# Attention on x minus its mean: the first layernorm's 1/sigma moves to the bias step, and u is formed ahead of the sum of squares

## The chip, the cores and the metric

The kernel runs as one program on the 8 cores of one Trainium2 chip. Each core takes 2048 of the 16384 rows of x and computes them from end to end; the cores exchange nothing. The metric is the device time of the slowest core in microseconds (us), and less is better.

## The reference

`x` is [4, 4096, 2048] in float32. Two layers follow one another, each `x = x + layernorm(f(layernorm(x)))`:

```python
def _layernorm(x, axis=-1, eps=1e-5):
    m = jnp.mean(x, axis=axis, keepdims=True)
    v = jnp.var(x, axis=axis, keepdims=True)
    return (x - m) / jnp.sqrt(v + eps)
# f of the first layer: the "attention" is a matrix of decays, upper triangular
out = jnp.einsum('bes,st->bet', x, Wr + Wc)     # Wr[i,j] = w0[i]*dv0**(j-i), Wc[i,j] = w1[j]*dv1**(j-i), j >= i
out = out + bias.astype(x.dtype)
# f of the second layer: a gated FFN with 2:4 sparsity, I = 8192
h = silu(x @ w_gate) * (x @ w_up)
h_sparse = _sparsify_2to4(h)                    # of each 4 neighbours the 2 largest stay
return h_sparse @ w_down
```

A product with Wr is a running sum with decay of `u * w0`; a product with Wc is a running sum with decay of `u`, times w1 afterwards. Both are linear in u = layernorm(x).

## The kernel before, in words

A core's 2048 rows are 16 row tiles of 128 rows (i = 0 to 15), four of which make a group g. The first layer is work of VectorE (DVE) and ScalarE (ACT) alone. For each row tile it is cut into steps, whose names stand in L60:

- on ACT: **F1** (L717 to 722) sums x (L706) and forms minus the mean, nmx (L721). **F2** (L723 to 732) sums the squares of x minus the mean (L708), then Ln (L726), Exp (L729: rx = 1/sigma) and bx = nmx * rx (L731). **F3** (L733 to 739) writes u = x * rx + bx in bf16 (L738). There is one buffer u, so F3 also waits until the row tile before has been through SC1.
- on DVE (L583 to 629): **C0** S0 = u * w0 (L590); **SC0** the first scan (L596); **SC1** the second scan, of u (L602); **MW** times w1 (L609); **MB** plus the bias (L613); **TT** S0 + S1 with the sum over the row (L617).
- then **R2** on ACT (mean and sigma of that, L740 to 749), **YY** on DVE (x + layernorm, L624), **V1** and **V2** on ACT (the layernorm ahead of the FFN, L750 to 768; V2 writes vst, L767), **TR** on TensorE (PE; 16 transposes, L503) and **CV** on ACT (two copies into vT, L781). CV and the FFN's activation are on ACT as well.

The gate and up products of the FFN run on PE in 256 slots (q): each is 32 matmuls of 128x512, gate (L523) and up (L526) in turn, 64 units of four slots. After each slot ACT takes Silu (L794) and DVE the product h (L639); after four slots DVE masks (L643 to 663). Block 1 (slots 0 to 19) works on group 0 alone, block 2 (20 to 59) on groups 0 and 1, later blocks on more. The first slot needs the transposes of row tiles 0 to 3; the steps of row tiles 4 to 15 are put between the slots. PE itself runs the transposes of a row tile in program order between two slots, so a late V2 holds PE up even where the data is needed much later. The last third is the down product (L546).

Which step stands in which slot of ACT, DVE and PE is found by a planner at build time (`plan`, L71 to 143): a list schedule with a fixed duration for each step (`US`, L64) and the conditions in `ready`. Semaphores make sure of the order whatever the real durations are.

The input x of a row tile lies in one of four buffers (three from row tile 4 on). SP stores y of a row tile after YY (L329) and loads the next x into the buffer (L324) when V2 is done and the store has landed. GpSimd (POOL) loads the weights with a cast (L448); the first loads are paced by the counter of the attention steps, `s_att`. The counters are `s_f` (four a row tile, from F1 and F2), `s_u` (u is there), `s_att` (six a row tile), `s_r2`, `s_y`, `s_v`, `s_vst`.

Of the kernel before, what the change touches and what calls it, by code (L numbers as in the profile page):

```python
# [7 lines left out]
F32 = mybir.dt.float32  # L8
BF16 = mybir.dt.bfloat16
U16 = mybir.dt.uint16  # L10
AF = mybir.ActivationFunctionType
ALU = mybir.AluOpType
# [7 lines left out]
NT = R // 128  # L20
# [37 lines left out]


C0, SC0, SC1, MW, MB, TT, YY, F1, F2, F3, R2, V1, V2, CV, TR = range(15)  # L60
CHAIN = [C0, SC0, SC1, MW, MB, TT]
ACTS = [CV, R2, V1, V2, F3, F2, F1]

US = {C0: 2.4, SC0: 4.5, SC1: 4.5, MW: 2.4, MB: 2.4, TT: 2.5, YY: 2.7, F1: 2.6, F2: 3.3,  # L64
# [5 lines left out]
def plan():  # L70

    vec, sca, ten = ([[] for _ in range(NSLOT)] for _ in range(3))
    end, x_in, chunk, silu, hmul = {}, {i: 10.0 + 4.0 * i for i in range(4)}, {}, {}, {}
    nxt = [0] * 15

    def at(i, k):
        return 0.0 if i < 0 else end.get((i, k), 1e9)

    def ready(i, k):
        return {F1: max(x_in.get(i, 1e9), at(i - 1, F2)), F2: at(i, F1),
                F3: max(at(i, F2), at(i - 1, SC1)), R2: at(i, TT), V1: at(i, YY),
                V2: max(at(i, V1), at(i - 1, TR)), CV: at(i, TR),
                TR: max(at(i, V2), at(i - 1, CV)),
                C0: max(at(i, F3), at(i - 1, TT)),
                SC0: max(at(i, C0), at(i - 1, YY) if i == NG else 0.0),
                SC1: max(at(i, SC0), at(i - 1, YY)), MW: at(i, SC1), MB: at(i, MW),
                TT: at(i, MB), YY: at(i, R2)}[k]

    def give(table, q, i, k, t):
        end[i, k] = t + US[k]
        nxt[k] += 1
        table[q].append((i, k))
        return end[i, k]

    tp = ta = tv = 0.0
    qp = qa = qv = 0
    while nxt[CV] < NT:
        t = min(tp, ta, tv)  # L100
        if t == tp:
            g, sp = UNITS[qp // 4]
            free = qp < 3 or hmul.get(qp - 3, 1e9) <= t
            has_v = at(4 * g + 3, CV) <= t
            i = nxt[TR]
            if i < NT and ready(i, TR) + (LATE if qp else 0.5) <= t and (free or not has_v):
                tp = give(ten, qp, i, TR, t)
            elif free and has_v:
                tp = chunk[qp] = t + CHUNK
                qp += 1  # L110
            else:
                tp += 0.1
        elif t == ta:
            todo = [k for k in ACTS if nxt[k] < NT and ready(nxt[k], k) + (1.0 if qp else 0.5) <= t]
            if chunk.get(qa, 1e9) <= t and (qa < 2 or hmul.get(qa - 2, 1e9) <= t):
                ta = silu[qa] = t + SILU
                qa += 1
            elif todo:
                i, k = nxt[todo[0]], todo[0]
                ta = give(sca, qa, i, k, t)  # L120
                if k == V2 and i in X_NEXT:
                    x_in[X_NEXT[i]] = max(ta, at(i, YY) + LOAD) + LOAD
            else:
                ta += 0.1
        else:
            n = sum(nxt[k] for k in CHAIN)
            if silu.get(qv, 1e9) <= t:
                tv = hmul[qv] = t + HMUL
                qv += 1
                tv += MASK if qv % 4 == 0 else 0.0  # L130
            elif nxt[YY] < NT and ready(nxt[YY], YY) + 0.2 <= t:
                tv = give(vec, qv, nxt[YY], YY, t)
            elif n < 6 * NT and ready(n // 6, CHAIN[n % 6]) + 0.1 <= t:
                tv = give(vec, qv, n // 6, CHAIN[n % 6], t)
            else:
                tv += 0.1
    return vec, sca, ten
# [30 lines left out]
def build_core():  # L168
# [16 lines left out]
    with st:  # L185
        A = nc.alloc_sbuf_tensor
# [7 lines left out]
        nmx = A("nmx", [128, NT], F32).ap()  # L194
        qx = A("qx", [128, NT], F32).ap()
        lx = A("lx", [128, NT], F32).ap()
        rx = A("rx", [128, NT], F32).ap()
        bx = A("bx", [128, NT], F32).ap()
        la = A("la", [128, NT], F32).ap()
        ra = A("ra", [128, NT], F32).ap()  # L200
        ncs = A("ncs", [128, NT], F32).ap()
# [23 lines left out]
        S0 = AA("S0", D, F32, R1 + 16384)  # L225
        S1 = AA("S1", D, F32, R1 + 24576)
# [3 lines left out]
        bb = AA("bb_s", D, BF16, R1 + 49152)  # L230
# [345 lines left out]
        def _(v):  # L576
# [5 lines left out]
            def attn(i, step):  # L582
# [16 lines left out]
                elif step == SC1:  # L599
                    if i:  # L600
                        v.wait_ge(s_y, 2 * i - 1)
                    v.tensor_tensor_scan(S1[:, :], dvc[:, 1:2].broadcast_to([128, D]),  # L602
                                         u_[:, :], 0.0, ALU.mult,
                                         ALU.add).then_inc(s_att, 1)
                elif step == MW:
                    if i == 0:
                        v.wait_ge(d_cg, 32)
                    v.wait_ge(s_att, a0 + 3)
                    v.tensor_tensor(S1[:, :], S1[:, :], w1b[:, :],  # L609
                                    ALU.mult).then_inc(s_att, 1)  # L610
                elif step == MB:
                    v.wait_ge(s_att, a0 + 4)
                    v.tensor_tensor(S1[:, :], S1[:, :], bb[:, :],  # L613
                                    ALU.add).then_inc(s_att, 1)
                elif step == TT:
                    v.wait_ge(s_att, a0 + 5)
                    v.scalar_tensor_tensor(S1[:, :], S0[:, :], 1.0, S1[:, :],  # L617
                                           ALU.mult, ALU.add,
                                           accum_out=sa[:, i:i + 1]).then_inc(s_att, 1)
                elif step == YY:  # L620

                    v.wait_ge(s_r2, 3 * (i + 1))
                    xy = xt[x_buf(i)][:, :]
                    v.scalar_tensor_tensor(xy, S1[:, :], ra[:, i:i + 1], xy,  # L624
                                           ALU.mult, ALU.add,
                                           accum_out=sy[:, i:i + 1]).then_inc(s_y, 1)
                    v.tensor_tensor(ncs[:, i:i + 1], nma[:, i:i + 1],
                                    ra[:, i:i + 1], ALU.mult).then_inc(s_y, 1)
# [68 lines left out]
        def _(s):  # L697
# [15 lines left out]
            def attn(i, step):  # L713
                c = slice(i, i + 1)
                x = xt[x_buf(i)][:, :]
                f0, r0, v0 = 4 * i, 3 * i, 4 * i
                if step == F1:  # L717
                    s.wait_ge(d_x[x_buf(i)],
                              16 * sum(x_buf(j) == x_buf(i) for j in range(i + 1)))
# [3 lines left out]
                elif step == F2:  # L723
# [3 lines left out]
                                 scale=1.0 / D).then_inc(s_f, 1)  # L727
                    s.wait_ge(s_f, f0 + 2)
                    s.activation(rx[:, c], lx[:, c], AF.Exp, scale=-0.5).then_inc(s_f, 1)  # L729
                    s.wait_ge(s_f, f0 + 3)  # L730
                    s.activation(bx[:, c], nmx[:, c], AF.Copy,  # L731
                                 scale=rx[:, c]).then_inc(s_f, 1)
                elif step == F3:  # L733
                    s.wait_ge(s_f, f0 + 4)
                    if i:

                        s.wait_ge(s_att, 6 * (i - 1) + 3)
                    s.activation(u_[:, :], x, AF.Identity, bias=bx[:, c],  # L738
                                 scale=rx[:, c]).then_inc(s_u, 1)
                elif step == R2:  # L740
                    s.wait_ge(s_att, 6 * (i + 1))
                    s.activation(nma[:, c], sa[:, c], AF.Copy,
# [140 lines left out]
```

## Time and profile before

| | us |
|---|---|
| median of 3 timed runs | 2812.84 |
| lowest, highest | 2812.65, 2813.61 |
| span of the profiled execution (slowest core, core 5) | 2811.5 |
| spans of the 8 cores | 2806.7 to 2811.5 |

The time of the profiled execution itself is not listed apart from its span; the median of the timed runs is 1.3 us above this span, which is what lies around the first and last instruction. PE is busy for 95% of the span, DVE for 34%, ACT for 20%. The granted clock is between 0.997 and 0.998 on all cores, and both dies are alike (2808.9 and 2808.8 us). The rows below are read in two ways: a row of the timeline gives start, duration, engine and line, and in brackets the idle time of the engine ahead of it with what ended it; the difference of two starts gives what a step costs its engine, gaps included.

### The profile page before, as it was taken

How to read it: one execution, taken by the hardware profiler on the slowest of the kernel's cores; microseconds unless marked ns; L12 is line 12 of the kernel's file. 1: busy time of each engine (PE TensorE's matmuls, PEld its weight loads, DVE VectorE, ACT ScalarE, POOL GpSimd, SP SyncE). 2: the span in 40 equal slices, each digit the busy share in tenths (PEclk: the TensorE clock that was granted, in tenths of full speed). 3: DMA queues.
4: the chain of work that ended last, by engine and by line, in shares of the span. 5: the costliest groups of instructions: out<-in, count | busy, mean ns of one | idle time of the engine just before them, and what ended most of it. 6: DMA issues, size and time to landing. Idle time of an engine off the chain costs nothing.

```text
span 2811.5 us, 30966 instructions; the slowest of 8 cores (2806.7 to 2811.5 us)
## 1 busy us (share of the span) xinstructions
PE 2675.2 (95%) x12544; PEld 1220.5 (43%) x12544; DVE 944.6 (34%) x1058; ACT 573.6 (20%) x814; POOL 161.7 (6%) x310
## 2 busy tenths in 40 slices
PE   0299999999999999999999999999999999999997
PEld 0144444444444444444444444444444444444443
DVE  6888988323232323232332323231002002002002
ACT  5787776200000000000000000000002001001002
POOL 1011000100000001100000000000000000000000
PEclk9999999999999999999999999999999999999999
DMA  9699765655676587982633625437558557556632
GB/s 179 147 191 203 159 156 122 123 92 84 113 110 95 81 143 126 134 133 47 113 60 68 107 49 84 75 113 252 208 228 289 192 213 265 216 209 248 231 150 90
DMA packets 76669, 414.68 MB, mean 147 GB/s; under 512 B 8432, under 2 KB 8432, under 8 KB 60272
## 3 DMA queue, kind: packets, MB, share of 16 engines
q0 software_dynamic: 44064, 176.70, 39.1%
q1 hardware_dynamic: 32464, 235.98, 22.9%
q8 instruction: 102, 1.67, 0.2%
q14 instruction: 39, 0.32, 0.0%
HBM read 489.72 MB, written 100.66 MB: 210 GB/s over the span
## 4 chain that ended last, share of the span: by engine, by line
PE 88%; ACT 4%; DVE 3%; DMA 2%; issue 2%; ACTq 0%; SPq 0%; DVEq 0%
PE ps L546 31%; PE ps L523 28%; PE ps L526 28%; DMA xt<-x 2%; ACT junk L708 1%; DVE S L602 1%; ACT junk L706 1%; DMA dvb<-dv 0%; DMA yd<-xt 0%; DVE xt L624 0%; DVE S L590 0%; DVE S L613 0%; DVE S L609 0%; ACT u L738 0%; ACT vst L767 0%
## 5 line engine op out<-in xcount | busy, mean ns | idle before, releaser
L523 PE MATMUL ps<-vT,wpk 128*128 128x512 bf16 x4096 | 1555.1, 380 | 2.9 <-ACT vT L781 2.9
L526 PE MATMUL ps<-vT,wpk 128*128 128x512 bf16 x4096 | 1555.1, 380 | 0.0
L546 PE MATMUL ps<-wdb,hsb 128*128 128x512 bf16 x4096 | 884.2, 379 | 0.0
L523 PEld LDWEIGHTS ps<-vT,wpk 128*128 128x128 bf16 x4096 | 401.4, 98 | 486.6 <-issue 6.3
L526 PEld LDWEIGHTS ps<-vT,wpk 128*128 128x128 bf16 x4096 | 401.3, 98 | 483.4 <-issue 3.0
L546 PEld LDWEIGHTS ps<-wdb,hsb 128*128 128x128 bf16 x4096 | 400.8, 98 | 483.3
L639 DVE TENSOR_TENSOR h<-sg,ps 128x512 bf16<-128x512 f32 x256 | 175.6, 686 | 986.0 <-ACT sg L794 983.7
L794 ACT ACTIVATE sg<-ps 128x512 f32<-128x512 f32 x256 | 152.4, 596 | 1305.2 <-PE ps L526 1304.8
L840 DVE BATCH_NORM_STATS2 st6z<-zb 128x6 f32<-128x512 f32 x64 | 43.2, 690 | 688.5 <-ACT zb L822 688.4
L448 POOL DMA_DIRECT2D wpk<-gu x208 | 110.4, 536 | 1636.8 <-PE ps L526 1554.5
L822 ACT COPY zb<-ps 128x512 f32<-128x512 f32 x64 | 37.0, 583 | 712.0 <-PE ps L546 712.0
L503 PE MATMUL ps<-eye_s,vst 128*128 128x128 bf16 x256 | 20.1, 242 | 117.4 <-ACT vst L767 117.4
L660 DVE TENSOR_TENSOR habs<-habs,t 128x2048 bf16<-128x2048 bf16 x64 | 78.4, 1225 | 7.0 <-DVE t L657 0.5
L663 DVE TENSOR_TENSOR h<-h,habs 128x2048 bf16<-128x2048 bf16 x64 | 78.4, 1225 | 6.7
L596 DVE TENSOR_TENSOR_SCAN S<-dvc,S 128x2048 f32<-128x2048 f32 x16 | 70.8, 4424 | 1.6
L503 PEld LDWEIGHTS ps<-eye_s,vst 128*128 128x128 bf16 x256 | 18.2, 109 | 121.2 <-issue 118.7
L602 DVE TENSOR_TENSOR_SCAN S<-dvc,u 128x2048 f32<-128x2048 f32 x16 | 70.7, 4416 | 0.2
L692 DVE SCALAR_TENSOR_TENSOR zb<-zb,rz,yb 128x1024 f32<-128x1024 f32 x32 | 39.6, 1280 | 81.8 <-DMA yb<-yd 81.8
L812 ACT ACTIVATE zb<-zb,nbz 128x1024 f32<-128x1024 f32 x32 | 35.6, 1140 | 86.3 <-DVE zb L692 86.0
L484 POOL DMA_DIRECT2D out<-zb x15 | 8.0, 536 | 744.7 <-ACT zb L812 744.7
L643 DVE TENSOR_SCALAR habs<-h 128x2048 uint16<-128x2048 uint16 x64 | 44.5, 695 | 7.1 <-DVE h L639 0.5
L649 DVE TENSOR_TENSOR mx<-habs 128x1024 bf16<-128x1024 bf16 x64 | 44.3, 693 | 6.7
(56 smaller groups left out, 731.5 us busy)
## 6 DMA issues: line engine op xcount, KB each, us to landing
wdb<-wdc SPq DMA_DIRECT2D x64, 2048.0 KB, 8.6
wpk<-gu POOLq DMA_DIRECT2D x208, 512.0 KB, 13.0
hsd<-h SPq DMA_DIRECT2D x64, 512.0 KB, 8.2
wdc<-wd POOLq DMA_DIRECT2D x64, 512.0 KB, 22.1
hsb<-hsd SPq DMA_DIRECT2D x32, 1024.0 KB, 11.0
xt<-x SPq DMA_DIRECT2D x16, 1024.0 KB, 12.7
yd<-xt SPq DMA_DIRECT2D x16, 1024.0 KB, 9.6
yb<-yd POOLq DMA_DIRECT2D x16, 1024.0 KB, 19.8
```

The lines of the kernel that those rows point to most:

```text
L448: p.dma_start(out=wpk[BUF[n]][:, q * HB:(q + 1) * HB], in_=gu_d[c, :, q * HB:(q + 1) * HB]).then_inc(d_wg[BUF[n]], 16)
L523: t.matmul(gp[q % 3], wp[:, 256 * k:256 * k + 128], mv, start=(k == 0), stop=(k == KT - 1), skip_group_check=True)
L526: mm = t.matmul(pp[q % 3], wp[:, 256 * k + 128:256 * k + 256], mv, start=(k == 0), stop=(k == KT - 1), skip_group_check=True)
L546: mm = t.matmul(z, hsb[sc][:, c * G + rt * 128:c * G + rt * 128 + 128], wdb[n % NWB][:, c * HD + q * 512:c * HD + q * 512 + 512], start=(s ...
L596: v.tensor_tensor_scan(S0[:, :], dvc[:, 0:1].broadcast_to([128, D]), S0[:, :], 0.0, ALU.mult, ALU.add).then_inc(s_att, 1)
L602: v.tensor_tensor_scan(S1[:, :], dvc[:, 1:2].broadcast_to([128, D]), u_[:, :], 0.0, ALU.mult, ALU.add).then_inc(s_att, 1)
L639: v.tensor_tensor(hb[:, r * G:(r + 1) * G], sg[q % 2][:, :], pp[q % 3], ALU.mult).then_inc(s_h, 1)
L643: v.tensor_scalar(habs.bitcast(U16)[:, :], hb.bitcast(U16)[:, :], 0x7FFF, None, ALU.bitwise_and).then_inc(s_msk, 1)
L649: v.tensor_tensor(mxv, hv[:, :, 0, :], hv[:, :, 1, :], ALU.max)
L660: v.tensor_tensor(h3, h3, t1[:, :].unsqueeze(1).broadcast_to([128, 4, G]), ALU.is_ge).then_inc(s_msk, 1)
L663: v.tensor_tensor(hb[:, :], hb[:, :], habs[:, :], ALU.mult).then_inc(s_hs, 1)
L794: s.activation(sg[q % 2][:, :], gp[q % 3], AF.Silu).then_inc(s_silu, 1)
```

## The change

The first layernorm's division by sigma is taken out of u. Now u = x - mean, in bf16, and needs only nmx. Since everything up to the bias is linear in u, 1/sigma (rx) is applied where the bias is added: S1 = (S1 + S0) * rx + bias, with the sum over the row taken there. So TT becomes a plain addition ahead of MB, and MB becomes a scalar_tensor_tensor with the per-partition scalar rx and an accumulated sum. The instruction that formed bx goes, 16 small ACT instructions in all. F3 depends on F1 instead of F2, and the planner is told so.

```diff
-CHAIN = [C0, SC0, SC1, MW, MB, TT]
+CHAIN = [C0, SC0, SC1, MW, TT, MB]
...
-                F3: max(at(i, F2), at(i - 1, SC1)), R2: at(i, TT), V1: at(i, YY),
+                F3: max(at(i, F1), at(i - 1, SC1)), R2: at(i, MB), V1: at(i, YY),
...
-                SC1: max(at(i, SC0), at(i - 1, YY)), MW: at(i, SC1), MB: at(i, MW),
-                TT: at(i, MB), YY: at(i, R2)}[k]
+                SC1: max(at(i, SC0), at(i - 1, YY)), MW: at(i, SC1), TT: at(i, MW),
+                MB: max(at(i, TT), at(i, F2)), YY: at(i, R2)}[k]
...
+                elif step == TT:
+                    v.wait_ge(s_att, a0 + 4)
+                    v.tensor_tensor(S1[:, :], S1[:, :], S0[:, :],
+                                    ALU.add).then_inc(s_att, 1)
                 elif step == MB:
-                    v.wait_ge(s_att, a0 + 4)
-                    v.tensor_tensor(S1[:, :], S1[:, :], bb[:, :],
-                                    ALU.add).then_inc(s_att, 1)
-                elif step == TT:
+
                     v.wait_ge(s_att, a0 + 5)
-                    v.scalar_tensor_tensor(S1[:, :], S0[:, :], 1.0, S1[:, :],
+                    v.wait_ge(s_f, 3 * i + 3)
+                    v.scalar_tensor_tensor(S1[:, :], S1[:, :], rx[:, i:i + 1], bb[:, :],
                                            ALU.mult, ALU.add,
                                            accum_out=sa[:, i:i + 1]).then_inc(s_att, 1)
...
-                f0, r0, v0 = 4 * i, 3 * i, 4 * i
+                f0, r0, v0 = 3 * i, 3 * i, 4 * i
...
-                    s.wait_ge(s_f, f0 + 3)
-                    s.activation(bx[:, c], nmx[:, c], AF.Copy,
-                                 scale=rx[:, c]).then_inc(s_f, 1)
                 elif step == F3:
-                    s.wait_ge(s_f, f0 + 4)
+                    s.wait_ge(s_f, f0 + 1)
                     if i:
 
                         s.wait_ge(s_att, 6 * (i - 1) + 3)
-                    s.activation(u_[:, :], x, AF.Identity, bias=bx[:, c],
-                                 scale=rx[:, c]).then_inc(s_u, 1)
+                    s.activation(u_[:, :], x, AF.Identity,
+                                 bias=nmx[:, c]).then_inc(s_u, 1)
```

What it moves, in three places. The first is ACT at the very start of the program, row tile 0 (x in xt_43) and the start of row tile 1 (xt_44). Before:

```order
L706 ACTIVATE junk,sx<-xt_43 128x2048
L721 ACTIVATE nmx<-sx 128x1
L708 ACTIVATE junk,qx<-xt_43,nmx 128x2048
L726 ACTIVATE lx<-qx,cpk_s 128x1
L729 ACTIVATE rx<-lx 128x1
L731 ACTIVATE bx<-nmx,rx 128x1
L738 ACTIVATE u<-xt_43,bx,rx 128x2048
L706 ACTIVATE junk,sx<-xt_44 128x2048
```

And with the change (the lines of the changed file are off by one or two):

```order
L707 ACTIVATE junk,sx<-xt_43 128x2048
L722 ACTIVATE nmx<-sx 128x1
L736 ACTIVATE u<-xt_43,nmx 128x2048
L709 ACTIVATE junk,qx<-xt_43,nmx 128x2048
L727 ACTIVATE lx<-qx,cpk_s 128x1
L730 ACTIVATE rx<-lx 128x1
L707 ACTIVATE junk,sx<-xt_44 128x2048
```

The u of row tile 0 stands four instructions further up, and bx is gone. In the same stretch F3 of row tile 1 moves ahead of F2 of row tile 2, and R2 of row tile 0 ahead of F2 of row tile 3; from there on the order of ACT's steps is as it was.

The second place is DVE in row tile 0, behind the two scans. Before:

```order
L602 SCALAR_TENSOR_TENSOR S_46<-dvc,u 128x2048
L609 TENSOR_TENSOR S_46<-S_46,w1b_s 128x2048
L613 TENSOR_TENSOR S_46<-S_46,bb_s 128x2048
L617 SCALAR_TENSOR_TENSOR S_46,sa<-S_45,S_46 128x2048
L590 TENSOR_TENSOR S_45<-u,w0b_s 128x2048
```

And with the change:

```order
L601 SCALAR_TENSOR_TENSOR S_46<-dvc,u 128x2048
L608 TENSOR_TENSOR S_46<-S_46,w1b_s 128x2048
L612 TENSOR_TENSOR S_46<-S_46,S_45 128x2048
L618 SCALAR_TENSOR_TENSOR S_46,sa<-S_46,rx,bb_s 128x2048
L589 TENSOR_TENSOR S_45<-u,w0b_s 128x2048
```

The number of DVE instructions is the same; the two middle ones change their kind and places (here and in all 16 row tiles, also where a slot lies between them).

The third place is ACT shortly before PE's first slot: F2 of row tile 5, then CV of row tile 2 and R2 of row tile 3. Before:

```order
L708 ACTIVATE junk,qx<-xt_44,nmx 128x2048
L726 ACTIVATE lx<-qx,cpk_s 128x1
L729 ACTIVATE rx<-lx 128x1
L731 ACTIVATE bx<-nmx,rx 128x1
L781 COPY vT<-ps 128x8x128 x2
L742 ACTIVATE nma<-sa 128x1
L708 ACTIVATE junk,qa<-S_46,nma 128x2048
```

And with the change:

```order
L709 ACTIVATE junk,qx<-xt_44,nmx 128x2048
L727 ACTIVATE lx<-qx,cpk_s 128x1
L730 ACTIVATE rx<-lx 128x1
L779 COPY vT<-ps 128x8x128 x2
L740 ACTIVATE nma<-sa 128x1
L709 ACTIVATE junk,qa<-S_46,nma 128x2048
```

Only bx has gone here. In all later slots the planner puts every step of ACT and PE where it stood; on DVE only TT and MB change places.

## Rows read from the trace of the kernel before

**Rows 1.** The page, busy time of each engine over the whole span.

```profile
PE 2675.2 (95%) x12544; PEld 1220.5 (43%) x12544; DVE 944.6 (34%) x1058; ACT 573.6 (20%) x814; POOL 161.7 (6%) x310
```

**Rows 2.** Stretch 0:130, core 5: us, PE, PEld, DVE, ACT, POOL, PEclk, DMA, GB/s.

```profile
0.00:130.00 130.00, 11.78 (x75) 8.12 (x76) 100.82 (x50) 88.10 (x122) 11.44 (x25) 1.00 0.83 174
```

**Rows 3.** Timeline of core 5, row tile 0: squares, u, first instruction on u.

```profile
17.59 2.00 ACT L708 ACTIVATE junk<-xt,nmx 128x2048 bf16<-128x2048 f32 x1
...
20.85 2.09 ACT L738 ACTIVATE u<-xt,bx,rx 128x2048 bf16<-128x2048 f32 x1
...
23.05 2.29 DVE L590 TENSOR_TENSOR S<-u,w0b_s 128x2048 f32<-128x2048 bf16 x1 [8.88 <-ACT u L738]
```

**Rows 4.** Timeline of core 5, from R2 of row tile 2 to the first slot.

```profile
89.08 0.20 ACT L749 ACTIVATE ra<-la 128x1 f32<-128x1 f32 x1
90.04 2.33 DVE L624 SCALAR_TENSOR_TENSOR xt<-S,ra,xt 128x2048 f32<-128x2048 f32 x1
...
92.47 0.20 ACT L752 ACTIVATE nmy<-sy 128x1 f32<-128x1 f32 x1 [3.19 <-DVE ncs L627]
...
110.48 2.35 DVE L624 SCALAR_TENSOR_TENSOR xt<-S,ra,xt 128x2048 f32<-128x2048 f32 x1 [3.97 <-ACT ra L749]
...
125.67 0.59 PE L523 MATMUL ps<-vT,wpk 128*128 128x512 bf16 x1 [2.89 <-ACT vT L781]
```

**Rows 5.** Timeline of core 5 on ACT: what follows rx (with bx), and ra (without).

```profile
104.93 0.20 ACT L729 ACTIVATE rx<-lx 128x1 f32<-128x1 f32 x1
...
105.43 0.99 ACT L781 COPY vT<-ps 128x1024 bf16<-128x1024 bf16 x1
...
157.15 0.20 ACT L749 ACTIVATE ra<-la 128x1 f32<-128x1 f32 x1
157.37 1.28 ACT L794 ACT_TABLE_LOAD   x1
...
270.20 0.20 ACT L729 ACTIVATE rx<-lx 128x1 f32<-128x1 f32 x1
...
270.81 1.28 ACT L794 ACT_TABLE_LOAD   x1
...
296.65 0.20 ACT L749 ACTIVATE ra<-la 128x1 f32<-128x1 f32 x1
296.79 1.91 ACT L706 ACTIVATE junk<-xt 128x2048 bf16<-128x2048 f32 x1
```

**Rows 6.** DVE by line and shape, core 5, 0 to 126 us.

```profile
L602 DVE TENSOR_TENSOR_SCAN S<-dvc,u 128x2048 f32<-128x2048 f32 x5 | 22.1, 4415 | 0.1
...
L613 DVE TENSOR_TENSOR S<-S,bb_s 128x2048 f32<-128x2048 f32 x5 | 11.5, 2292 | 0.5
...
L624 DVE SCALAR_TENSOR_TENSOR xt<-S,ra,xt 128x2048 f32<-128x2048 f32 x4 | 9.3, 2334 | 4.0 <-ACT ra L749 4.0
```

**Rows 7.** Timeline of core 5, later: ACT behind slot 8, F1 of row tile 10, transposes.

```profile
191.91 1.28 ACT L794 ACT_TABLE_LOAD   x1 [0.90 <-PE ps L526]
...
257.97 1.91 ACT L706 ACTIVATE junk<-xt 128x2048 bf16<-128x2048 f32 x1 [6.59 <-DMA xt<-x]
...
314.86 1.05 PE L503 MATMUL ps<-eye_s,vst 128*128 128x128 bf16 x16 [2.10 <-ACT vst L767]
...
409.01 1.06 PE L503 MATMUL ps<-eye_s,vst 128*128 128x128 bf16 x16
```

**Rows 8.** Busy time by stretch, core 5, just behind the transposes at 314.86.

```profile
315.70:319.20 3.50, 3.50 (x13) 1.36 (x11) 3.40 (x4) 1.78 (x2) 0.00 (x0) 0.52 0.84 132
```

**Rows 9.** Timeline of core 0, the same two transposes.

```profile
313.47 0.72 PE L503 MATMUL ps<-eye_s,vst 128*128 128x128 bf16 x10 [0.94 <-ACT vst L767]
...
407.57 1.05 PE L503 MATMUL ps<-eye_s,vst 128*128 128x128 bf16 x16 [1.48 <-ACT vst L767]
```

**Rows 10.** Timeline of core 1: the first instruction on u and the first slot.

```profile
20.99 2.29 DVE L590 TENSOR_TENSOR S<-u,w0b_s 128x2048 f32<-128x2048 bf16 x1 [8.88 <-ACT u L738]
...
123.62 0.59 PE L523 MATMUL ps<-vT,wpk 128*128 128x512 bf16 x1 [2.90 <-ACT vT L781]
```

More of the change, by code:

```diff
@@ L82, in ready @@
         return {F1: max(x_in.get(i, 1e9), at(i - 1, F2)), F2: at(i, F1),
-                F3: max(at(i, F2), at(i - 1, SC1)), R2: at(i, TT), V1: at(i, YY),
+                F3: max(at(i, F1), at(i - 1, SC1)), R2: at(i, MB), V1: at(i, YY),
                 V2: max(at(i, V1), at(i - 1, TR)), CV: at(i, TR),
                 TR: max(at(i, V2), at(i - 1, CV)),
-                C0: max(at(i, F3), at(i - 1, TT)),
+                C0: max(at(i, F3), at(i - 1, MB)),
                 SC0: max(at(i, C0), at(i - 1, YY) if i == NG else 0.0),
-                SC1: max(at(i, SC0), at(i - 1, YY)), MW: at(i, SC1), MB: at(i, MW),
-                TT: at(i, MB), YY: at(i, R2)}[k]
+                SC1: max(at(i, SC0), at(i - 1, YY)), MW: at(i, SC1), TT: at(i, MW),
+                MB: max(at(i, TT), at(i, F2)), YY: at(i, R2)}[k]
     def give(table, q, i, k, t):
@@ L197, in build_core @@
         rx = A("rx", [128, NT], F32).ap()
-        bx = A("bx", [128, NT], F32).ap()
         la = A("la", [128, NT], F32).ap()
```

## The prediction

> **What bounds the kernel now.** I read the page first, then busy time by stretch, then the timeline of the slowest core, then TensorE's waits. On the page TensorE (PE) is busy for 95% of the span, VectorE (DVE) for 34%, ScalarE (ACT) for 20% [rows 1], so a change on DVE and ACT seems to touch nothing. By stretch it is otherwise: in the first 130 us PE works 11.78 us, DVE 100.82 and ACT 88.10 [rows 2]. PE's first slot starts at 125.67 [rows 4], and it cannot start before the attention of four row tiles is done. From there on PE is almost gapless, so each us by which that start moves moves the end.
>
> Inside the head the bound passes between two engines. ACT writes the first u from 20.85 on; DVE starts on it at 23.05 after 8.88 us of waiting [rows 3]. Then DVE runs without a wait through C0, SC0, YY, SC1, MW, MB, TT of row tiles 0 to 2 up to YY of row tile 2 at 90.04. From 92.47 the path lies on ACT: V1, F1, V2, F3, F2, CV, R2 without a gap, for which DVE waits 3.97 us at 110.48; then YY, V1, F1, V2, F2, CV, and PE waits for that CV until 125.67 [rows 4].
>
> Later PE stands still twice more: transposes of row tile 9, 2.10 us on core 5 [rows 7] and 0.94 on core 0 [rows 9]; transposes of row tile 12, 1.48 us on core 0 [rows 9], no wait on core 5 [rows 7]. Both times V2 was late. Core 5 has no second wait because it lost time before: behind its 2.10 us of idle PE's granted clock was 0.52 of full for 3.5 us, which is the 1.2 GHz level [rows 8], and at half the pace that costs 1.7 us. Core 0 lost less there and waited more later.
>
> **The change, part by part: the head (core 5).**
> - F3 of row tile 0 goes ahead of F2. It starts where the squares start now, at 17.59 instead of 20.85: 3.26 us. No row shows Identity with a bias and no scale operand on this shape. Bounds: 1.91 (plain Copy with sum, [rows 5]) and 2.09 (as now); I take 2.00, the Square with only a bias from the same tile [rows 3]. DVE starts 3.26 + 0.09 = 3.35 earlier.
> - TT as a plain addition: 2.29, like every DVE instruction with two tensors here [rows 6]: 0. MB as scalar_tensor_tensor with rx per partition, sum and a bf16 second tensor: no row has all of it. Nearest is YY with 2.33 [rows 6], against 2.29 of the old MB; I take +0.04. Lower bound 2.29; upper bound 4.42, the scan, the slowest DVE instruction with a per-partition operand [rows 6]. Three of them lie between DVE's start and YY of row tile 2: +0.12. The accumulator's read only changes its owner.
> - bx goes. Behind rx with bx the next large instruction starts 0.50 later (104.93 to 105.43), or 0.61 where a table load follows (270.20 to 270.81); behind ra, which has no such follower, 0.14 (296.65 to 296.79) and 0.22 (157.15 to 157.37) [rows 5]. So 0.36 and 0.39 a piece. On the ACT part of the path lie F2 of row tiles 5 and 6: 0.72; and u of row tile 4: 0.09.
> - The other F1, F2 and F3 are covered by DVE. Closest is R2 of row tile 2: ra starts at 89.08, YY at 90.04 [rows 4]. It moves with DVE and gains bx of row tile 4 besides. MB's new wait for rx is free: squares to rx take 3.26 - 0.36 and start 2.0 later than now, at 19.6, so rx of row tile 0 is there by about 22.5; C0, both scans, MW and TT put MB at about 36 [rows 3, 6]. On DVE only C0 of the next row tile is queued behind it.
>
> Head: 3.35 - 0.12 + 0.72 + 0.09 = 4.04. The first slot moves from 125.67 to 121.63.
>
> **Behind the head.** The chain that makes V2 of row tiles 9 and 12 late starts at slot 8, the last Silu for which ACT waited for PE (191.91, [rows 7]); from there ACT and DVE are behind PE. On it lie: bx of row tiles 8 and 9 (2 x 0.39) less one MB (0.04) up to V2 of row tile 7, which frees the buffer for x of row tile 10. ACT waits for that load 6.59 us, until 257.97 [rows 7]. So 0.74 arrives there if the transfer takes what it took. Then bx of 10 and 11 (0.39 + 0.36), u of 11 (0.09), one MB (-0.04): V2 of row tile 9 comes 1.54 earlier. Then bx of 12, 13, 14 (0.39 + 2 x 0.36), u of 12 (0.09), three MB (-0.12): V2 of row tile 12 comes 2.62 earlier. PE can take no more of it than it waits: on core 0 0.94 + 1.48 = 2.42. On core 5 the first wait falls to 0.56, about what core 0 survived at full clock (0.94), so the half-rate stretch should go as well, and the bound becomes V2 of row tile 12, as on core 0. I take 2.4 for both.
>
> Sum: 4.04 + 2.4 = 6.4 us. From the span 2811.5 that makes 2805.1. The median of the runs lies 1.3 above the span, and the same parts stand in each execution, so 2812.84 - 6.4 = 2806.4. That is 0.23%. About 0.2%, 5.6 us, is what a measurement of this kernel can tell from no change, so the forecast lies just past it: the head alone (4.0) would not.
>
> **What is late next.** The first slot still waits for the CV of row tile 3, with ACT's chain ahead of it; PE will still wait at row tile 12, and a little at 9 on some cores.
>
> **The rivals.**
> 1. The x loads do not come along. In the head the DMA engines are busy for 0.83 of the time [rows 2], mostly with weight loads, which are only partly paced by DVE. If x of row tile 4 arrived at its old time, its F1 would start up to 3.2 late, which is what DVE has moved (3.35 - 0.12). The cover in front of YY of row tile 2 is 0.96 less the 0.3 from ra to YY, plus bx and u (0.45) [rows 4, 5], 1.1 in all, so 2.1 would be lost: 2808.5. The same at row tile 10 would take 0.7. The Trainium skill, DMA: Bandwidth & Descriptors, section "Issuing engines are not separate DMA queues", says that transfers started by different engines run on the same 16 DMA engines and interleave; by that rule nothing protects SP's loads from POOL's. Against it: on core 1 the first u came 2.06 earlier (20.99 against 23.05) and the first slot 2.05 earlier (123.62 against 125.67) [rows 3, 4, 10]; the whole loop of stores and loads came along.
> 2. Only the head gains. ACT's and DVE's chain behind slot 8 may be tied to PE or to a transfer in a place that I took for free; the transfer for row tile 10 must only take 0.7 longer to eat that term. Then 4.0 to 5.3: 2807.5 to 2808.8.
> 3. Nothing. The Trainium skill, Perfetto Trace Analysis, section "Identifying the Most-Contended Engine", says to find the most-contended engine by occupancy and to work on that one first. As a mechanism here: work of engines at 34% and 20% is hidden behind one at 95% [rows 1], and the time stays 2812.8. Against it stand the 118 us without PE work in the first 130 [rows 2] and DVE's 8.88 us of waiting for u [rows 3].
> 4. Slower: the new MB. Eight lie on the path (three in the head, five behind). At 0.04 each they cost 0.3. If float32 times a per-partition scalar plus bf16 with a sum ran at the scan's 4.42, each would cost 2.13, together 17 against the 6.7 of gains (6.4 with the 0.3 put back): 10 us slower, 2823. It decides from 0.84 a piece (6.7 / 8). For it: no row shows this mix. Against it: bf16 operands, per-partition scalars and sums stand in rows of 2.29 to 2.33 each by itself [rows 3, 6].
>
> **How the numbers follow.** The forecast's own case, head and tail both gained, 0.60; its spread is 2805.2 to 2807.3 (u at 1.91, MB at 2.29 on one side; one transfer some tenths longer on the other). Rival 2 0.22, rival 1 0.11, rival 3 0.03, rival 4 0.04. The range goes from 2805.0 to 2808.9: it leaves out rivals 3 and 4 and the ends of the others. Faster by over 0.2% means below 2807.2: most of the first case and a little of rival 2, 0.57. Within 0.2%: the rest of it, most of rivals 1 and 2, and rival 3, 0.39. Slower by over 0.2%: 0.04, rival 4. That the change does not do what it says can be left out: u stands ahead of the squares in the order of ACT's instructions.
>
> **What the profile of the changed kernel would show.** Core 5 or another late core: the u instruction at 2.00; the MB with the sum at 2.33 and no idle time for rx ahead of it; DVE gapless from its first instruction on u up to YY of row tile 2; from that first instruction to the first slot 101.9 us (now 125.67 - 23.05 = 102.6, less 0.72 and 0.09, plus 0.12). PE's first slot near 121.6 on late cores and 119.6 on early ones. Idle ahead of the transposes of row tile 9 below 0.6, of row tile 12 below 1.4, and no stretch at half clock between. It would be wrong if F1 of row tile 4 showed idle time for its x, if YY of row tile 2 waited for ra, or if PE found a new wait, on weights or on another row tile's V2.

## The result, and the profile after

| | us |
|---|---|
| changed kernel, median of 17 runs | 2807.71 |
| kernel before, median of 17 runs beside it | 2813.22 |
| ratio, with its 95% interval | 0.9981 [0.9973, 0.9990] |
| span of the profiled execution (slowest core, core 3) | 2805.9 (before 2811.5) |
| mean span of the 8 cores | 2804.1 (before 2809.0) |

In 6 of the changed kernel's 17 runs and 3 of the other's the cores of one die or both ran at a lower granted clock, as in some runs of every kernel here, so the ratio and every median from here on are formed from the other runs (2807.25 and 2812.94 in this comparison, three runs of eight for u5_later), and the rows of u5_later are from cores at the full clock.

The change saves 5.7 us by these medians and 5.5 by those of all runs, where 6.4 was forecast: 2807.7 (or 2807.25) against 2806.4, inside the range of 2805.0 to 2808.9. The interval of the ratio holds 0.998, so the runs can't tell on which side of the bound of 0.2% the saving lies.

The head of the changed kernel. The timeline of core 3, row tile 0, from F1 to the new MB (start, duration, engine, line; in brackets the idle time of the engine ahead, and what ended it):

```profile
15.07 1.91 ACT L707 ACTIVATE junk<-xt 128x2048 bf16<-128x2048 f32 x1
...
17.45 2.00 ACT L736 ACTIVATE u<-xt,nmx 128x2048 bf16<-128x2048 f32 x1
19.36 1.99 ACT L709 ACTIVATE junk<-xt,nmx 128x2048 bf16<-128x2048 f32 x1
19.56 2.29 DVE L589 TENSOR_TENSOR S<-u,w0b_s 128x2048 f32<-128x2048 bf16 x1 [5.48 <-ACT u L736]
...
33.19 2.29 DVE L612 TENSOR_TENSOR S<-S,S 128x2048 f32<-128x2048 f32 x1
...
35.67 2.35 DVE L618 SCALAR_TENSOR_TENSOR S<-S,rx,bb_s 128x2048 f32<-128x2048 f32 x1 [0.18 <-DVE S L612]
```

u is now the first large instruction behind the row sum, and takes 2.00 us; DVE waits 5.48 us for it, where it waited 8.88 [rows 3]. From the start of F1 to DVE's first instruction on u it is 4.49 us, and it was 7.90 (15.15 to 23.05 on core 5). The new MB takes 2.35 and has 0.18 of idle time ahead of it. rx had been there since 22.1: the time is not a wait for it.

The same core later, up to PE's first slot:

```profile
113.63 1.91 ACT L707 ACTIVATE junk<-xt 128x2048 bf16<-128x2048 f32 x1 [0.74 <-DMA xt<-x]
...
120.53 1.91 ACT L779 COPY vT<-ps 128x1024 bf16<-128x1024 bf16 x2
...
122.58 0.59 PE L522 MATMUL ps<-vT,wpk 128*128 128x512 bf16 x1 [2.51 <-ACT vT L779]
```

The slot starts at 122.58; before it was 125.67 on the core of rows 4. F1 of row tile 6 stands in the middle of the path of ACT, and waits 0.74 for its x, a wait that no core had in the profiled execution before. On core 4 it is F1 of row tile 5:

```profile
94.00 1.91 ACT L707 ACTIVATE junk<-xt 128x2048 bf16<-128x2048 f32 x1 [0.65 <-DMA xt<-x]
```

Behind the head, on core 3, F1 of row tile 10 and the transposes of row tiles 9 and 12, to be held against rows 7 and 9:

```profile
254.30 1.91 ACT L707 ACTIVATE junk<-xt 128x2048 bf16<-128x2048 f32 x1 [6.65 <-DMA xt<-x]
...
310.38 0.83 PE L502 MATMUL ps<-eye_s,vst 128*128 128x128 bf16 x12 [1.35 <-ACT vst L765]
...
403.35 1.05 PE L502 MATMUL ps<-eye_s,vst 128*128 128x128 bf16 x16 [0.35 <-ACT vst L765]
```

And busy time by stretch just behind the first of them (us, PE, PEld, DVE, ACT, POOL, granted clock, DMA, GB/s):

```profile
311.40:314.90 3.50, 3.50 (x18) 1.57 (x16) 3.40 (x4) 1.60 (x2) 0.00 (x0) 1.00 0.89 178
```

No stretch at 0.52 follows any more [rows 8], on any core. The wait at row tile 12 has nearly gone; the one at row tile 9 costs 0.4 to 1.5 us on the eight cores (a wait at a transpose is counted here and below by the pace of the matmuls, 0.22 us from start to start, which makes it 0.16 longer than the idle time in the bracket).

**Where the time is, over all cores.** Single cores mislead here, since two things differ from core to core and from run to run in every kernel: when F1 of row tile 0 starts (13.1 to 15.6 us in these two executions), and how long PE's first matmuls come 0.43 us apart instead of 0.215, the pace of 1.2 instead of 2.4 GHz. Compare cores 0 and 2 of the changed kernel from 124 to 126 us, 8 matmuls against 6 (the clock column shows 1.00 for both, but the trace's clock records begin only at 125.1 on core 0 and at 127.0 on core 2, where the spacing changes; ahead of them the spacing shows the pace):

```profile
124.00:126.00 2.00, 2.00 (x8) 0.83 (x7) 1.90 (x3) 0.91 (x3) 0.00 (x0) 1.00 0.00 0
...
124.00:126.00 2.00, 2.00 (x6) 0.73 (x5) 1.90 (x3) 1.03 (x2) 0.00 (x0) 1.00 0.00 0
```

That slow start lasts 2.3 to 5.8 us, half of which is lost. With it subtracted, everything from the end of the copies of row tile 3 to the last matmul is 2662.9 to 2663.1 us in every kernel here, plus PE's waits at transposes, plus what a lowered clock costs: half the length of a stretch at half clock, and 3/16 of one at 0.8125 (the last section shows such stretches). So the table below, my own sums from the timelines, means over the 8 cores of one profiled execution each, splits the span: A from F1 of row tile 0 to DVE's first instruction on u; B from there to YY of row tile 2; C from there to the end of the copies of row tile 3; D from there to the last matmul less the slow start; W is what of D is waiting at transposes, K what is a lowered clock.

```
kernel            A     B      C      D        W     K
before           7.89  67.00  35.49  2666.17  2.82  0.42
changed          4.49  67.37  35.13  2664.26  1.32  0
bx_kept          4.49  67.37  35.45  2666.66  3.32  0.44
u_late           7.21  67.37  34.62  2664.04  0.63  0.40
one_wait         4.49  67.30  34.61  2663.48  0.17  0.19
w_later          4.49  67.37  34.62  2664.09  1.11  0
tr_late          4.49  67.37  34.92  2663.52  0     0.65
before_tr_late   7.90  67.01  35.68  2662.93  0     0
both             4.49  67.34  34.87  2662.88  0     0
all_three        4.49  67.31  34.61  2662.94  0     0
f_later          4.49  67.30  32.71  2664.37  1.22  0.21
u5_later         4.49  67.30  29.20  2662.93  0     0     (cores 4 to 7)
```

From before to the changed kernel: A -3.40, B +0.37, C -0.36, D -1.91, in all -5.3. F1 of row tile 0 happened to start 0.31 later, and the slow start cost 0.08 more, which gives the -4.9 of the mean span.

### The profile page after: what moved, and what is told of

It reads as the page before. It is cut to its first block, busy times and chain, and to the rows that moved or that the text cites. A ratio compares the mean times of both kernels' runs of the same rounds, so it can differ in the third digit from the quotient of the medians.

```text
span 2805.9 us, 30950 instructions; the slowest of 8 cores (2802.6 to 2805.9 us)
## 1 busy us (share of the span) xinstructions
PE 2673.1 (95%) x12544; PEld 1220.0 (43%) x12544; DVE 945.6 (34%) x1058; ACT 567.9 (20%) x798; POOL 162.0 (6%) x310
## 4 chain that ended last, share of the span: by engine, by line
PE 87%; ACT 4%; DVE 3%; issue 3%; DMA 2%; ACTq 0%; DVEq 0%; SPq 0%
PE ps L545 31%; PE ps L522 28%; PE ps L525 28%; ACT junk L709 1%; DMA xt<-x 1%; DVE S L601 1%; ACT junk L707 1%; DVE S L612 1%; DVE S L608 1%; DMA yd<-xt 0%; DMA dvb<-dv 0%; ACT sg L792 0%; DVE S L589 0%; ACT L727 0%; DVE S L595 0%
```

## The experiments

My theory after the result: the head gains what was forecast for u and bx; it gives back 0.12 a piece for the new MB, of which half is the price of its second wait, and 0.5 for x loads that come late because DVE's faster start lets the paced weight loads go earlier too; the rest of the gain is only idle time of PE at row tiles 9 and 12. Rivals: bx on its own is free; the earlier u brings nothing that the x loads don't take away; the MB's cost is its arithmetic; the gap at the tail is limited by x transfers. Each kernel is the changed one with the edit shown, except where it says otherwise. The kernel before, run beside them, had medians between 2811.9 and 2812.9, so differences of some tenths between experiments are read from the distances in the traces, of one profiled execution each.

**bx_kept.** The small instruction behind rx is put back (its result unused), with its semaphore count.

```diff
                     s.activation(rx[:, c], lx[:, c], AF.Exp, scale=-0.5).then_inc(s_f, 1)
+                    s.wait_ge(s_f, f0 + 3)
+                    s.activation(bx[:, c], nmx[:, c], AF.Copy,
+                                 scale=rx[:, c]).then_inc(s_f, 1)
```

> The changed kernel with the bx instruction put back behind rx (its result is used by nobody). Theory: each bx costs ACT 0.36 to 0.39 us, and two lie on the way to the first slot, about five between the first slot and V2 of row tile 12. From the first instruction on u to the end of the copies ahead of the first slot 102.5 becomes about 103.2 (median of the cores), from there to the last matmul 2666.0 becomes about 2667.7, the time about 2.3 us longer than that of the changed kernel (2810.0). Rival: ACT has time to spare there and bx was covered; then both distances and the time stay within 0.3 us.

Measured: 2809.76, ratio 0.9986 [0.9974, 0.9998], 2.5 us above the changed kernel. Its timeline, core 4, behind F2 of row tile 5, and PE at row tile 12 on the same core:

```profile
102.54 0.20 ACT L731 ACTIVATE rx<-lx 128x1 f32<-128x1 f32 x1
102.84 0.29 ACT L733 ACTIVATE bx<-nmx,rx 128x1 f32<-128x1 f32 x1
103.04 1.91 ACT L783 COPY vT<-ps 128x1024 bf16<-128x1024 bf16 x2
...
404.92 1.05 PE L503 MATMUL ps<-eye_s,vst 128*128 128x128 bf16 x16 [1.68 <-ACT vst L769]
```

With bx it is 0.50 from rx to the next large instruction, as before [rows 5]; without, 0.11 (101.78 to 101.89 on core 3 of the changed kernel). On cores without a wait for x, C is 35.38 with two bx and 34.60 without: 0.39 a piece. D is 2.4 larger, and with that no smaller than before the change. So the small instruction of 0.29 us, 16 times in all, is the whole gain behind the head, and 0.8 in it.

**u_late.** The planner again puts F3 behind F2, and nothing else.

```diff
-                F3: max(at(i, F1), at(i - 1, SC1)), R2: at(i, MB), V1: at(i, YY),
+                F3: max(at(i, F2), at(i - 1, SC1)), R2: at(i, MB), V1: at(i, YY),
```

> The changed kernel with u formed behind the sum of squares again (planner rule only; bx stays away, 1/sigma stays in the bias step). Theory: only the start of DVE moves; from the start of F1 to the first DVE instruction on u 4.49 becomes 7.4 (2.9 later, F2 without bx), everything behind it keeps its distance, the time rises by 2.9 to about 2810.6. Rival (x loads against weight loads): part of the early start was given back because x of row tiles 4 to 6 came late; then the idle time of ACT ahead of those F1 vanishes on all cores, the distance to the first slot falls from 102.5 to 101.9 and the time rises by only 2.3 to 2.5.

Measured: 2809.36, ratio 0.9990 [0.9966, 1.0014]. DVE's first instruction on u, core 4:

```profile
23.18 2.29 DVE L589 TENSOR_TENSOR S<-u,w0b_s 128x2048 f32<-128x2048 bf16 x1 [8.20 <-ACT u L736]
```

A is 2.72 larger (2.9 was expected), yet the median only 2.1: C falls to 34.62, since the waits for x all but vanish (0.29 on one core). Between these two executions the rival was right: the earlier u is worth 2.7, and the x loads take 0.5 of it. The other traces show that this share is not fixed. With the early u and the weight loads paced as in the changed kernel, F1 of a row tile from 4 to 6 waits for its x (by over 0.15 us) on 18 of 48 cores: six in the changed kernel, none in one_wait, one to four in bx_kept, tr_late, both and f_later. The late head is not free of it either, with 3 of 24 cores. This is core 6 of before_tr_late, which has the head of the kernel before:

```profile
95.31 1.91 ACT L706 ACTIVATE junk<-xt 128x2048 bf16<-128x2048 f32 x1 [0.87 <-DMA xt<-x]
```

So an early u makes the wait more frequent, and the 0.5 in the mean of C is the largest share that any of these executions shows.

**one_wait.** From row tile 2 on, F2 stands ahead of F3 in ACT's order. F3 may then wait for rx, which costs it nothing, and MB, which depends on u through the scans, needs no wait for rx of its own.

```diff
-                    v.wait_ge(s_f, 3 * i + 3)
+                    if i < 2:
+                        v.wait_ge(s_f, 3 * i + 3)
...
-                    s.wait_ge(s_f, f0 + 1)
+                    s.wait_ge(s_f, f0 + (3 if i >= 2 else 1))
```

> The changed kernel, MB without its wait for rx from row tile 2 on (F3 waits for rx instead, which the order of ACT's steps makes free, so that u implies rx). Theory: the second wait costs DVE about 0.08 us at each MB (0.17 of idle ahead of it where one wait shows about 0.10); one of the eight MBs on the path ahead of the first slot and five behind it lose it: distances shorter by 0.1 and by 0.4, the time by 0.4 to 0.5. Rival: the gap comes from the instruction with a per-partition operand behind an instruction that writes the same tile; then nothing changes.

Measured: 2805.89, ratio 0.9973 [0.9962, 0.9985]. DVE of core 5 in row tile 3, where MB has one wait:

```profile
96.75 2.29 DVE L612 TENSOR_TENSOR S<-S,S 128x2048 f32<-128x2048 f32 x1
99.15 2.35 DVE L619 SCALAR_TENSOR_TENSOR S<-S,rx,bb_s 128x2048 f32<-128x2048 f32 x1
```

From the end of TT (96.75 + 2.29 = 99.04) to MB it is 0.11, and 0.18 or 0.17 with two waits, both long satisfied. The rival, that the gap comes from the instruction itself, is out: it is the same instruction. B falls by 0.07, with one MB in it that lost its wait. So a new MB costs 0.06 in duration (2.35 against 2.29) and 0.07 in its second wait. This execution had no waits for x, which the edit does not explain, and W fell by 1.15 where 0.4 was expected behind the first slot; so its gain of 1.4 over the changed kernel isn't the wait's alone.

**tr_late and before_tr_late.** The planner takes the transposes 8 us behind V2 instead of 5, in the changed kernel and in the one before.

```diff
-LATE = 5.0
+LATE = 8.0
```

> The changed kernel with the transposes of row tiles 5, 9, 10, 11 one slot later and of 12 two slots later (LATE = 8 in the planner). Theory: PE's remaining idle time behind the first slot (0.4 to 1.5 at row tile 9, 0.4 at row tile 12) is only due to V2 being late by program order; the waits vanish, from the first slot to the last matmul 2666.0 becomes 2664.8 or less, the time falls by 1.0 to 1.5 to about 2806.4. Rival: vst has one buffer, so the next V2 waits for the later transposes and the wait comes back at another row tile; then the distance stays within 0.5.

> The kernel before with the transposes of row tiles 5 and 9 to 12 one or two slots later (LATE = 8). Theory: the part of the change's gain behind the first slot (2668.06 to 2666.23, mean of the cores, first slot to last matmul) is nothing but less idle time of PE at row tiles 9 and 12. If the later transposes hide it already, the distance here falls to about 2664.9 and the time by 3.1 to about 2810.1, and what is left between this kernel and the changed one with the same edit (2805.8) is the head alone, 3.4 to 4.3 us. Rival: in the kernel before V2 is later by another 1.5 to 2.6, so some of the wait comes back and the distance stays above 2666.

Measured: 2805.80, ratio 0.9972 [0.9961, 0.9984], and 2809.20, ratio 0.9969 [0.9933, 1.0006]. The transposes of row tiles 9 and 12 in tr_late, core 0:

```profile
315.64 1.06 PE L502 MATMUL ps<-eye_s,vst 128*128 128x128 bf16 x16
...
415.01 1.06 PE L502 MATMUL ps<-eye_s,vst 128*128 128x128 bf16 x16
```

No bracket, on any core of either kernel. D less K falls to 2662.9 in both, and the difference between the two medians is 3.4, close to that of their heads (A, B and C together 3.8 apart). That settles the tail: all that the change gained there was waiting at two transposes, and one number in the planner takes all of it in the kernel before as well.

**w_later.** The paced weight loads of the head wait for attention steps further on.

```diff
-                    p.wait_ge(s_att, 3 * (m - 1))
+                    p.wait_ge(s_att, 3 * m + 3 if m < 7 else 24)
```

> The changed kernel with the weight loads 2 to 8 paced later in the head (load m waits for 3m + 3 attention steps, at most 24, instead of 3m - 3). Theory: the idle time of ACT ahead of F1 of row tiles 4 to 6 (0.3 to 0.9 us on five of eight cores) comes from weight loads that share the DMA engines; with fewer of them under way it vanishes on all cores and the copies ahead of the first slot end 101.97 behind the first instruction on u everywhere (mean now 102.49), the time falls by up to 0.5. Rival: the loads that are put off now meet x of row tile 6 or the first slots, and an idle time of 0.5 or more appears there or PE waits for weights.

Measured: 2806.64, ratio 0.9964 [0.9930, 0.9999]. F1 of row tile 6 on core 3, which waited 0.74:

```profile
111.44 1.89 ACT L707 ACTIVATE junk<-xt 128x2048 bf16<-128x2048 f32 x1
```

None of F1 of row tiles 4 to 6 waits on any core, and from DVE's first instruction on u to the end of the copies it is 101.97 to 102.04 on all eight, where it was 101.97 to 102.96. One execution without these waits would prove little, since one_wait had none either; but all_three and u5_later, which hold the weight loads back as well, have none, which makes 0 of 24 cores against the 18 of 48. So the x waits come from the weight loads beside them. What the pacing does not reach is x of row tile 8: F1 of that row tile waits for it on three cores here, as on four of the changed kernel. This is core 7:

```profile
191.29 1.91 ACT L707 ACTIVATE junk<-xt 128x2048 bf16<-128x2048 f32 x1 [0.70 <-DMA xt<-x]
```

The mean span is 0.8 lower than the changed kernel's; the medians, 0.6 apart, can't tell the two kernels from each other.

**both** is one_wait and tr_late together, **all_three** adds w_later.

> The changed kernel with MB's wait for rx dropped from row tile 2 on and the transposes later (the edits of one_wait and tr_late together). Theory: the two add up only in the head, 0.07 there; behind the first slot PE no longer waits for V2, so a faster DVE chain gives nothing: about 2664.9 from first slot to last matmul, time 2805.7, as with tr_late alone. Rival: they add up in full, 2805.3 or less.

> The changed kernel with three edits together: MB waits for rx only in row tiles 0 and 1, the planner takes TR 8 us behind V2 instead of 5, and the paced weight loads of the head wait for later attention steps. Theory (each edit acts where it was measured alone): no idle time of ACT for x ahead of F1 of row tiles 4 to 6 on any core; from the start of F1 of row tile 0 to the first instruction on u 4.5 us, from there to the end of the copies of row tile 3 101.9; no idle time of PE at the transposes of row tiles 9 and 12; from the end of the copies to the last matmul 2664.9; median about 2805.3, 0.5 below the version without the later weights, 2.4 below the changed kernel. Rival: the weights that are held back are late for PE's first slots, which then wait for DMA (from the end of the copies to the last matmul 2665.5 or more); or the x waits were no part of the slowest core's time, and the median stays at 2805.8.

Measured: 2805.74, ratio 0.9959 [0.9928, 0.9991]; and 2805.42, ratio 0.9980 [0.9935, 1.0025] (beside a kernel before at 2811.88). By distances all_three did as expected on every core: A 4.49, B and C together 101.91 or 101.92, no wait for x, no wait at a transpose, D 2662.9. By the median it is 0.3 below both, which these runs can't tell from nothing: it expected 2805.3 and 0.5. What is left of the time above the head is PE at work.

**f_later.** Since only the head was left, the steps in it that aren't needed for the first slot are put off: F2 of row tile 5, F1 and F2 of row tile 6 go behind the copies of row tile 3 (on top of both; MB's and F3's waits follow the order).

```diff
-        return {F1: max(x_in.get(i, 1e9), at(i - 1, F2)), F2: at(i, F1),
+        return {F1: max(x_in.get(i, 1e9), at(i - 1, F2), at(3, CV) if i >= 6 else 0.0),
+                F2: max(at(i, F1), at(3, CV) if i >= 5 else 0.0),
```

> As both, and the planner may place F2 of row tile 5 and F1 and F2 of row tile 6 only behind the last copy ahead of the first slot. This uses what the change brought: u of row tile 5 needs only nmx. Theory: ahead of the first slot ACT is the bound from YY of row tile 2 on, and these steps lie on its way for nothing. R2 of row tile 3 can start 2.4 earlier (MB of row tile 3 is done then), V2 of row tile 3 another 2.2, the copy another 0.7: from YY of row tile 2 to the end of the copies 34.6 becomes about 29.3. Time 2805.7 - 5.3 = 2800.4. Rival: the attention of row tiles 4 to 7, put off and now closer to its deadline at slot 20, holds PE up behind the first slot (2664.9 becomes 2668 or more), and half or more of the gain is given back.

Measured: 2806.53, ratio 0.9961 [0.9925, 0.9998], where 2800.4 was expected. C fell to 32.71, not to 29.3. ACT on core 0 shows why, and PE on core 5 what came of it:

```profile
109.05 2.09 ACT L767 ACTIVATE vst<-xt,by,ry 128x2048 bf16<-128x2048 f32 x1
114.11 2.00 ACT L738 ACTIVATE u<-xt,nmx 128x2048 bf16<-128x2048 f32 x1 [2.97 <-DVE S L602]
116.02 1.90 ACT L781 COPY vT<-ps 128x1024 bf16<-128x1024 bf16 x2
```

```profile
342.99 1.12 PE L503 MATMUL ps<-eye_s,vst 128*128 128x128 bf16 x16 [3.41 <-ACT vst L767]
```

V2 of row tile 3 was early, but the planner had put u of row tile 5 ahead of the copies, and u waited 2.97 for a scan. The copies, and PE, waited behind it. The rival came true in part: D is 1.5 larger than in both, where it had 3 or more. The planner had put the transposes of row tile 10 ahead of slot 31, one slot earlier than in both, and V2 of that row tile ended 218.5 to 224.8 us behind the start of the slots, where it had been 217.5 to 218.6 in both: five cores waited 0.45 to 3.6 there.

**u5_later** is all_three with the steps of f_later put off, and u of row tile 5 too.

```diff
-                F3: max(at(i, F1), at(i - 1, SC1)), R2: at(i, MB), V1: at(i, YY),
+                F3: max(at(i, F1), at(i - 1, SC1), at(3, CV) if i == 5 else 0.0), R2: at(i, MB), V1: at(i, YY),
```

> The kernel all_three, with F2 of row tile 5 and F1 and F2 of row tile 6 planned behind the copies of row tile 3, and now u of row tile 5 as well (planner conditions only; the waits follow the new order). Theory: what kept the copies of row tile 3 late in f_later was u of row tile 5, which waited 3 us for SC1 of row tile 4. With it behind the copies, they start 1.3 us behind V2 of row tile 3, and the stretch from YY of row tile 2 to the end of the copies falls from 32.7 (f_later; 34.6 without any of this) to about 29.3. The steps put off must be done between PE's first slots: V2 of row tile 7 ends later by 10 us or more against the start of the slots, as in f_later. Theory for the total: PE waits for V2 at one or more later transposes on most cores, as there, and more than there since the planner puts more steps back; median 2803 if these waits stay below 1 us in all, 2807 or more if they reach 5. Rival: copies not before 31.5 because another ACT step stands ahead of them or waits.

Measured: 2799.6, 2799.7 and 2800.2, ratio 0.9958 [0.9942, 0.9973]. Core 4:

```profile
108.90 2.09 ACT L767 ACTIVATE vst<-xt,by,ry 128x2048 bf16<-128x2048 f32 x1
...
112.35 1.93 ACT L781 COPY vT<-ps 128x1024 bf16<-128x1024 bf16 x2 [1.35 <-PE ps L503]
...
114.42 0.58 PE L523 MATMUL ps<-vT,wpk 128*128 128x512 bf16 x1 [1.31 <-ACT vT L781]
...
343.49 1.06 PE L503 MATMUL ps<-eye_s,vst 128*128 128x128 bf16 x16
```

C is 29.20, as forecast to 0.1. The expected price was not paid, and the forecast of 2803 or more was too high: V2 of row tile 7 does end 10 us later against the start of the slots than in all_three, but the planner now puts the transposes of row tile 10 ahead of slot 32, where their V2 is done (217.5 to 221.4 us behind the start of the slots), and PE waits for V2 nowhere. That the planner's times fit the chip better here than in f_later is an argument; no run tests it. This kernel is 12.2 us below the one before and the best of this study, on three runs.

## Why the forecast was nearly right, and where it was wrong

- **What bounds the head, and u's move: right.** A fell by 3.40, forecast 3.35; u takes 2.00, as the Square it was sized by [rows 3]. The Trainium skill, ScalarE: Activation LUTs, section "What ACT_TABLE_LOAD costs", gives 93 ns for each per-partition operand of an ACTIVATE; u lost one and went from 2.09 to 2.00, so the trace agrees.
- **MB: mis-sized.** The sum had 0.04, the chip 0.12: 0.06 longer than the old MB, and 0.07 for a second wait that I had called free because rx is early. It is early; the wait costs its time all the same. Three in the head make 0.37 instead of 0.12, and those behind it 0.08 more each. Rival 4, which needed 0.84, was far off.
- **bx: right in size.** 0.39 a piece in the head, forecast 0.36. Nothing else on the path moved: DVE's wait for ra behind YY of row tile 2 became 3.42, from 3.97 [rows 4].
- **The x loads: missed.** The sum had them come along. They came 0.3 to 0.9 late on six of eight cores, 0.5 in the mean of C, and the three kernels with held-back weight loads show that the weight loads, which DVE's counter lets go, are what they collide with. Two signs that the prediction had named itself are there: F1 of row tile 4 waited for its x (0.3, on core 1 alone), and from the first instruction on u to the first slot it is 103.0 on core 3 (19.56 to 122.58), where 101.9 was forecast. That is rival 1, at a quarter of the 2.1 it allowed; in the other executions with the early u its share was smaller, down to none in one_wait, so that the size of this term in one execution is partly chance. The rule it cited, that transfers of different issuing engines interleave on the same 16 DMA engines (the Trainium skill, DMA: Bandwidth & Descriptors, "Issuing engines are not separate DMA queues"), describes this trace: holding back POOL's loads freed SP's. My argument against it, a core whose whole loop had come 2.06 earlier, was of a core on which the whole program started earlier; here only what follows u did.
- **The tail: its place right, its size too large.** It gave 1.91 in the mean (3.24 of waits and lost clock became 1.32), not 2.4. Step by step, against the end of the copies and with the slow start taken out: V2 of row tile 7 came 0.24 earlier, forecast 0.74; F1 of row tile 10, 0.05 later, forecast 0.74 earlier; from there to V2 of row tile 9, 0.78 less, forecast 0.80; from there to V2 of row tile 12, 1.14 less, forecast 1.08. So the step that failed is the one ahead of x of row tile 10. It has three parts. On cores where nothing new waited, V2 of row tile 7 came 0.5 earlier and not 0.74: against bx_kept the first bx on that way brings 0.40, but the second only 0.21, and MB takes 0.12. On four cores F1 of row tile 8 waited 0.1 to 0.6 for its x, which no core did before, and all the gain there was gone on two of them; core 1:

```profile
190.66 1.91 ACT L707 ACTIVATE junk<-xt 128x2048 bf16<-128x2048 f32 x1 [0.57 <-DMA xt<-x]
```

And from V2 of row tile 7 to F1 of row tile 10 it took 15.8 in the mean, 0.3 more than before; in bx_kept, u_late, one_wait and w_later, whose steps have the same order there, it is 15.4 to 15.6, so this part is chance. What x of row tile 8 collides with stays open: holding back the weight loads of the head did not remove its wait. Rival 2 had named the transfer for row tile 10.
- **The half-clock stretch: right.** PE's wait at row tile 9 was 2.26 on cores 2 and 5 before, with a stretch of 3.4 us at half clock behind it, and is 0.95 and 0.41 now, with none (idle times of 2.10, 0.79 and 0.24 in the brackets). But core 5 isn't different in kind from core 0: on core 6 a wait of 2.28 had none behind it.

Taken together: forecast 3.35 - 0.12 + 0.81 + 2.4 = 6.4; measured 3.40 - 0.37 + 0.89 - 0.53 + 1.91 = 5.3 by distances, and 5.7 in the medians. The forecast for "faster by over 0.2%" rested on 0.8 us of margin. MB and the x loads, set at 0.12 and nothing, took 0.9 together, and the tail gave 0.5 less than its term; that the total still came within 1.1 us of the forecast owes nothing to errors that cancel, since nearly all of them went the same way.

## What to carry to other kernels

Where an engine at 34% feeds one at 95%, look at the stretch ahead of the busy one's first instruction: each us there is a us of the end, and the small serial instructions behind a reduction count in full. When a step is made earlier, ask which transfers its counter releases, and put the critical load ahead of them. And when a planner orders the work by estimates, check where it and the chip disagree: here a step that waited 3 us in the wrong place hid 3.5 us, and a margin of 3 us more ahead of transposes was worth more than the whole change behind the head.

## What the runs showed of the hardware

- A second wait on a DVE instruction, for a semaphore satisfied long before, costs 0.07 us: the gap ahead of MB is 0.17 to 0.18 with two waits (changed kernel) and 0.10 to 0.11 with one (one_wait).
- A granted clock between the two levels. In tr_late cores 2 and 3 had 0.8125 of full for 4.1, 4.9 and 4.7 us, with PE busy throughout; core 1 beside them did not. It came in the profiled executions of four kernels (bx_kept, u_late, one_wait, tr_late), always on two neighbouring cores at once (0 and 1, or 2 and 3), and each stretch of 3.9 to 4.9 us costs 0.7 to 0.9 us by its length and clock. In that of u5_later the same 0.8125 held for 1220 us on cores 0 and 1 and for 1372 us on cores 2 and 3, at different times. Cores 2 and 1 of tr_late in the same 2 us:

```profile
140.00:142.00 2.00, 2.00 (x10) 0.80 (x8) 1.90 (x2) 1.79 (x4) 0.00 (x0) 0.81 0.98 313
```

```profile
140.00:142.00 2.00, 2.00 (x11) 0.91 (x10) 1.90 (x2) 1.80 (x4) 0.00 (x0) 1.00 1.00 299
```

- PE's slow start behind the idle stretch of the head varies: 2.3 to 5.7 us at the lower pace, 1.1 to 2.9 us lost, in the changed kernel from core to core. Together with a start of F1 that varies by 2.5 us in the kernels before and after, this is much of what the slowest core's time is chosen by, and more than most edits here are worth.
